# Two state-space blocks on one core: decay rows by DMA broadcast, masked on GpSimd, exponentials in place

## The chip, the cores and the metric

One Trainium2 chip, one core of it. The metric is device time in microseconds, from the first to the last instruction of one execution and the little that lies around it. The kernel before takes 3320.96 us, the median of three runs (3317.16 to 3329.24).

## What is computed

The input is 16 images of 192 channels and 32 x 32 positions. Each image goes through two blocks, each with a group normalisation ahead of it and a residual around it. The first block is a chunked state-space layer: eight chunks of 128 positions, twelve heads of 32 channels. Cut to the part that the change touches:

```python
dA_cs = jnp.cumsum(dt * A, axis=2)                       # per chunk of 128 positions and head
Lmat = jnp.exp(dA_cs[:, :, :, None, :] - dA_cs[:, :, None, :, :])
att = jnp.einsum('bcihn,bcjhn->bcijh', Ch, Bh) * Lmat * dtc[:, :, None, :, :]
att = jnp.where(causal[None, None, :, :, None], att, 0.0)
y_intra = jnp.einsum('bcijh,bcjhp->bcihp', att, xc)
```

The second block is a selective scan over the 1024 positions, with 192 channels by 16 states:

```python
h = jnp.exp(d_t[..., None] * A) * h + (d_t * x_t)[..., None] * b_t[:, None, :]
y_t = jnp.einsum('bdn,bn->bd', h, c_t)
```

## The kernel before

**Passes and slots.** The program is a row of passes, one for each image. In a pass the second block of image b runs beside the first block of image b+1. A pass has 48 slots, and every engine's code is written out slot by slot: what an engine does in slot s, and in which order, is fixed by hand, and engines meet at semaphores alone. The first pass has only a first block (image 0), the last only the end of a second block.

**Second block.** In slot s the kernel works on unit s (32 channels by 4 states on 128 partitions, half the positions). ScalarE makes the decay exponentials (`decay`, L993) some slots ahead, into the three-deep ring `dec` or into a free PSUM bank (`decay_bank` says which units get a bank). VectorE makes `wr` (L1279) and runs the scan (L1292). GpSimd multiplies the scanned states by C into `hc` (`states_by_c`, L782) and in the first half copies the carry (L785). TensorE sums `hc` over the states (`sum_states`).

**First block.** Slots 2 to 12 make the projections and the convolution. From slot 13 (SSD_AT) on, chunk c takes two slots: its first stage is slot 13 + 2c, and its stages run up to nine slots later, so several chunks are under way at once. `chunk_at(s, k)` gives the chunk that is at stage k in slot s. For chunk c:

- `rows` on TensorE (L1421 and the matmul behind it): for each of three groups of four heads, four transposing matmuls spread the cumulative sums along the free axis of a PSUM bank, and a matmul of `identb` and `maskneg` adds -1e30 above the diagonal. Group 0 stands at stage 0, groups 1 and 2 at stage 1. Banks 6 and 7 serve the groups in turn.
- `exp_rows` on ScalarE (L877): four activations for each group, from the bank into `att` (one of two buffers, `c % 2`). Group 0 at stage 1, groups 1 and 2 at stage 2, with `yzt` (L916), the scaled and transposed output of chunk c-2, between them.
- `transposed_x` on TensorE (stage 1, L1435 and L1436), copied by ScalarE into `xtok` (L929), multiplied by GpSimd (`scaled_x`, L741).
- `attention` on VectorE (stage 2, L1158): `att` times the product of B and C in bank 4 (`b_by_c`, which waits for `yzt` because it writes that bank).
- `chunk_output`, `output_by_token`, `from_state`, `own_state` and `gate` on TensorE, the layer normalisation on VectorE (L1147 to L1151), its reciprocal root on GpSimd (`layer_rstd`, L748 and L750), its application on ScalarE (L933), the output projection (`projected`) and the residual.

The order on TensorE within a chunk's two slots is: `b_by_c`, `own_state`, `gate`, `output_by_token`, `projected`, then `sum_states`, `transposed_x`, `from_state`, `chunk_output`, `transposed_y`.

The lines on GpSimd that the change extends:

```python
def first_block(n, s):
    c = chunk_at(s, 5)
    if c >= 0:
        layer_rstd(n, c)
    c = chunk_at(s, 1)
    if c >= 0:
        if c < NCH - 1:
            scaled_x(n, c)
```

Of the kernel before, what the change touches and what calls it, by code (L numbers as in the profile page):

```python
# [17 lines left out]
ALU = mybir.AluOpType  # L18
# [60 lines left out]
SSD_LAST = 9  # L79
PRE_AT = SSD_AT + 2 * (NCH - 1) + SSD_LAST  # L80
# [56 lines left out]

def decay_bank(i):

    if i < FRONT_UNITS:  # L140
        return (0, 1, None, None)[i % 4]
    if i >= 38:
        return i % 2
    return 6 + i % 2 if 31 <= i < 36 else None
# [39 lines left out]
def build(nc, scratch, x_d, inw_d, cw_d, cb_d, dtb_d, alog0_d, d0_d, nw_d, nb_d, outw_d,  # L184
          wp_d, bp_d, alog1_d, d1_d, dtb1_d, wo_d, bo_d, out_d):
    with ExitStack() as ctx:  # L186
# [16 lines left out]
        ROW_BANKS = (6, 6, 7)  # L203
# [110 lines left out]

        bc_d = nc.dram_tensor("bc_rows", (2, S1, 2, HALF), F32, kind="Internal").ap()
# [50 lines left out]
        row_ps = sig("row_ps", NCH * NRB)  # L366
# [120 lines left out]
        def _(sp):  # L487
# [122 lines left out]

            def shifted_copies(n, u, scan):
# [17 lines left out]
            def traffic(b, par, scan, end, first, load_next):  # L629
                for s in range(SLOTS):  # L630
# [51 lines left out]
        def _(pool):  # L682
# [15 lines left out]
            for t in (ident, identb, maskneg):  # L698
                made_before(nc.gpsimd.memset(t[:, :], 0.0))
# [16 lines left out]
            made_before(nc.gpsimd.affine_select(out=maskneg[:, :], in_=maskneg[:, :], compare_op=ALU.is_ge,  # L716
                                                fill=MASKED, base=0, pattern=[[1, P]], channel_multiplier=-1))
# [26 lines left out]

            def layer_rstd(n, c):
# [59 lines left out]
        def _(act):  # L805
# [62 lines left out]
            def exp_rows(n, c, r):  # L868

                act.wait_ge(row_ps.sem, row_ps.at(n, NRB * c + r + 1))  # L870
                if r == 0 and c == 0:
                    act.wait_ge(ncs_ready.sem, ncs_ready.at(n, 1))
                if r == 0 and c >= 2:
                    act.wait_ge(y_ps.sem, y_ps.at(n, c - 1))
                for k in range(HPB):
                    h = HPB * r + k
                    ins = nc.scalar.activation(att[:, c % 2, h, :], bank[ROW_BANKS[r]][:, k * Q:(k + 1) * Q], ACT.Exp,  # L877
                                               bias=ncs[:, c, h:h + 1])
                ins.then_inc(row_exp.sem, 1)

            def first_block(n, s, step, par, last, again):
# [19 lines left out]
                if s == 6:  # L901
# [3 lines left out]
                    nc.scalar.activation(wend[:, :, :], wend[:, :, :], ACT.Exp).then_inc(wexp_ready.sem, 1)  # L905
                c = chunk_at(s, 2)
# [16 lines left out]
                if c >= 0:  # L923
                    exp_rows(n, c, 0)
# [6 lines left out]
                if c >= 0:  # L931
                    act.wait_ge(lmr_ready.sem, lmr_ready.at(n, c + 1))
                    nc.scalar.activation(y0[:, c % 2, :], y0[:, c % 2, :], ACT.Identity, bias=lmr[:, c % 2:c % 2 + 1],  # L933
                                         scale=lrs[:, c % 2:c % 2 + 1]).then_inc(ynorm_ready.sem, 1)
                for k in range(K_ALL):
# [42 lines left out]
            def decay(n, i, prev, first):  # L978
# [8 lines left out]
                if first and i == 31:  # L987
                    act.wait_ge(row_exp.sem, row_exp.at(n + 1, NRB * NCH))
                if first and i == 38:
                    act.wait_ge(gated.sem, gated.at(n + 1, NCH))  # L990
                if first and i == 39:
# [338 lines left out]
        def _(pe):  # L1330
# [185 lines left out]
            def first_block(n, s, again):  # L1516
                for k, at in enumerate(FILL_AT):
# [18 lines left out]
                c = chunk_at(s, 0)  # L1536
                if c >= 0:
                    if c == 0:
                        pe.wait_ge(csum_ready.sem, csum_ready.at(n, 1))
                        pe.wait_ge(conv_done.sem, conv_done.at(n, 2 * len(CONV_ORDER)))  # L1540
                    if c >= 1:
                        pe.wait_ge(row_exp.sem, row_exp.at(n, NRB * c - 1))
                    rows(n, c, 0)
# [9 lines left out]
                if c >= 0:  # L1553
                    transposed_x(n, c)
                    if c >= 1:
                        from_state(n, c)
                    pe.wait_ge(row_exp.sem, row_exp.at(n, NRB * c + 1))
                    rows(n, c, 1)
# [160 lines left out]
```

## Time and profile before

| what | value |
|---|---|
| runs | 3317.16, 3320.96, 3329.24 us |
| profiled execution, span | 3318.1 us |
| median of the runs less that span | 2.9 us |
| busy share TensorE, VectorE, ScalarE, GpSimd | 83%, 82%, 58%, 55% |
| mean granted TensorE clock | 0.918 of full speed |
| moved by DMA | 290.89 MB |

A busy share is a mean over stages with different limits. The trace is read here by stages: the eight chunks of the first block of the image that is worked on between 876 and 962 us stand for all of them.

### The profile page before, as it was taken

The page shows a single profiled execution, that of the slowest core. Times are in us where ns is not written, and L with a number is a line of the kernel's source. Part 1 is how long each engine was busy: PE and PEld are TensorE (multiplying, and loading weights), DVE is VectorE, ACT ScalarE, POOL GpSimd, SP SyncE. Part 2 cuts the span into 40 slices and gives each one's busy share as a digit, 9 for nine tenths or more (in the row PEclk, how much of TensorE's full clock was granted, in tenths as well). Part 3 has the DMA queues.
Part 4 walks back from the last instruction along what each step waited for, and adds up shares of the span by engine and source line. Part 5 has one row for each costly group of instructions (what it writes and reads, how often), then busy time and mean ns, then how long its engine had stood idle before and what let it go on. Part 6 is the DMA issues. An engine that isn't in the chain of part 4 may idle for free. (4 is left out here: it accounts for less than half of the span.)

```text
span 3318.1 us, 60972 instructions
## 1 busy us (share of the span) xinstructions
PE 2745.2 (83%) x20064; PEld 1384.3 (42%) x20064; DVE 2732.5 (82%) x4350; ACT 1935.1 (58%) x4169; POOL 1813.3 (55%) x1620
## 2 busy tenths in 40 slices
PE   2878888888888888888888888889788888888855
PEld 1444535354352634435253453535345353533510
DVE  1358979888897988889888898988889798888987
ACT  1647475574747657475664747556474755747442
POOL 2116555564655556465555655556565555646576
PEclk8989899998989989899998999989898998989966
DMA  1123141422414142141423315152231414224131
GB/s 37 41 75 95 49 141 55 135 82 75 115 51 135 60 123 95 49 136 50 127 74 101 102 45 150 39 143 74 88 105 48 140 55 138 80 68 118 45 111 55
DMA packets 107438, 290.89 MB, mean 88 GB/s; under 512 B 26605, under 2 KB 28249, under 8 KB 107097
## 3 DMA queue, kind: packets, MB, share of 16 engines
q1 hardware_dynamic: 107096, 286.70, 28.9%
q8 instruction: 170, 2.79, 0.4%
q14 instruction: 172, 1.40, 0.2%
HBM read 181.83 MB, written 39.85 MB: 67 GB/s over the span
## 5 line engine op out<-in xcount | busy, mean ns | idle before, releaser
L782 POOL TENSOR_TENSOR hc<-hst,bcrep 128x512 f32<-128x512 f32 x768 | 1185.7, 1544 | 771.7 <-DVE hst L1292 751.2
L1341 PE MATMUL bank<-hc,sel 128*32 128x512 f32 x1536 | 441.9, 660 | 158.3 <-POOL hc L782 158.3
L1292 DVE TENSOR_TENSOR_SCAN hst<-dec,wr 128x512 f32<-128x512 f32 x320 | 501.9, 1569 | 49.1 <-ACT dec L993 30.4
L1279 DVE TENSOR_TENSOR wr<-durep,bcrep 128x512 f32<-128x512 f32 x768 | 514.0, 669 | 6.0 <-DMA bcrep<-bc_rows 6.0
L993 ACT ACTIVATE bank<-durep,aneg 128x512 f32<-128x512 f32 x304 | 209.1, 689 | 439.8 <-DVE hst L1292 380.0
L877 ACT ACTIVATE ssd<-bank,ncs 128x128 f32<-128x128 f32 x1536 | 439.2, 388 | 15.4 <-PE bank L1341 14.9
L993 ACT ACTIVATE dec<-durep,aneg 128x512 f32<-128x512 f32 x464 | 332.6, 730 | 111.8 <-DVE hst L1292 91.2
L1341 PE MATMUL bank<-xna,wt0a 128*128 128x128 f32 (+2 forms) x1024 | 317.0, 402 | 40.3 <-DVE xnb L1100 32.9
L1292 DVE TENSOR_TENSOR_SCAN hst<-bank,carry,wr 128x512 f32<-128x512 f32 x240 | 307.2, 1280 | 12.2 <-ACT bank L993 0.3
L1341 PE MATMUL bank<-ssd,wcv 64*32 64x512 f32 (+1 forms) x6144 | 311.6, 549 | 0.0
L1158 DVE TENSOR_TENSOR ssd<-ssd,bank 128x1536 f32<-128x1536 f32 x128 | 224.5, 1754 | 97.4 <-PE bank L1341 56.5
L741 POOL TENSOR_TENSOR ssd<-ssd,wend 128x384 f32<-128x384 f32 x112 | 175.0, 1562 | 198.0 <-ACT ssd L929 198.0
L748 POOL TENSOR_TENSOR lrs<-lve,neghalf 128x1 f32<-128x1 f32 x128 | 92.4, 722 | 338.8 <-DVE lve L1151 338.8
L1421 PE MATMUL bank<-ident,csum 128*128 128x128 f32 x1536 | 245.4, 283 | 26.4 <-ACT ssd L877 21.2
L929 ACT COPY ssd<-bank 128x512 f32<-128x512 f32 x128 | 75.3, 588 | 305.3 <-PE bank L1436 305.3
L785 POOL COPY carry<-hst 128x1 f32<-128x1 f32 x384 | 248.7, 648 | 0.0
L1341 PEld LDWEIGHTS bank<-xna,wt0a 128*128 128x128 f32 (+1 forms) x1024 | 176.6, 205 | 169.7 <-issue 86.1
L1421 PEld LDWEIGHTS bank<-ident,csum 128*128 128x128 f32 x1536 | 170.9, 138 | 134.8 <-issue 64.2
L1341 PE MATMUL bank<-ssd,wo 128*128 128x128 f32 (+1 forms) x1536 | 215.4, 283 | 7.2 <-DVE x1b L1172 7.2
L1341 PE MATMUL bank<-ssd 128*32 128x128 f32 (+1 forms) x3296 | 213.6, 294 | 0.0
L1341 PEld LDWEIGHTS bank<-hc,sel 128*32 128x32 f32 x1536 | 58.4, 111 | 361.0 <-POOL hc L782 235.7
L1292 DVE TENSOR_TENSOR_SCAN hst<-dec,carry,wr 128x512 f32<-128x512 f32 x144 | 196.0, 1361 | 2.2
(194 smaller groups left out, 4862.7 us busy)
## 6 DMA issues: line engine op xcount, KB each, us to landing
durep<-scratch SPq DMA_DIRECT2D x192, 512.0 KB, 3.9
bcrep<-bc_rows SPq DMA_DIRECT2D x128, 512.0 KB, 4.5
ssd<-stage SPq DMA_DIRECT2D x384, 140.4 KB, 2.9
ssd<-bcst SPq DMA_DIRECT2D x128, 74.4 KB, 2.5
xa<-in_x_dram SPq DMA_DIRECT2D x16, 512.0 KB, 3.7
scratch<-u SPq DMA_DIRECT2D x32, 256.0 KB, 2.1
scratch<-delta SPq DMA_DIRECT2D x32, 256.0 KB, 2.4
out_dram<-x1a SPq DMA_DIRECT2D x16, 512.0 KB, 4.9
```

Of the source, the lines that this page charges most:

```text
L741: nc.gpsimd.tensor_tensor(xw[:, c % 2, :].rearrange("p (h d) -> p h d", d=HD), xtok[:, c % 2, 0:DI].rearrange("p (h d) -> p h d", d=HD), b ...
L748: nc.gpsimd.tensor_tensor(lrs[:, k], lve[:, k], neghalf[:, 0:1], ALU.pow).then_inc(lrs_ready.sem, 1)
L782: nc.gpsimd.tensor_tensor(hc[:, i % CRING, :], hst[:, i % HRING, :], bcrep[:, g, 1, :], ALU.mult).then_inc(hc_ready.sem, 1)
L785: nc.gpsimd.tensor_copy(carry[:, i:i + 1], hst[:, i % HRING, HALF - 1:HALF]).then_inc(carried.sem, 1)
L877: ins = nc.scalar.activation(att[:, c % 2, h, :], bank[ROW_BANKS[r]][:, k * Q:(k + 1) * Q], ACT.Exp, bias=ncs[:, c, h:h + 1])
L929: nc.scalar.copy(xtok[:, c % 2, :], bank[B_XY][:, :]).then_inc(xt_copied.sem, 1)
L993: nc.scalar.activation(decay_of(i), durep[:, j % SLOTS_DU, 0, :], ACT.Exp, scale=aneg1[:, g * NB + k:g * NB + k + 1]).then_inc(decay_ready ...
L1158: nc.vector.tensor_tensor(a, a, bc(bank[B_CBT][:, 0:Q].unsqueeze(1), [P, NH, Q]), ALU.mult).then_inc(att_ready.sem, 1)
L1279: nc.vector.tensor_tensor(wr[:, i % WRING, :], durep[:, j % SLOTS_DU, 1, :], bcrep[:, g, 0, :], ALU.mult).then_inc(w_made.sem, 1)
L1292: nc.vector.tensor_tensor_scan(hst[:, i % HRING, :], decay_of(i), wr[:, i % WRING, :], carry[:, g:g + 1] if hf else 0.0, ALU.mult, ALU.add ...
L1341: return nc.tensor.matmul(out, lhsT, rhs, start=start, stop=stop, skip_group_check=True)
L1421: nc.tensor.matmul(ps[:, k * Q:(k + 1) * Q], bc(csum[:, 0, c, h:h + 1], [P, P]), ident[:, :], start=(k == 0), stop=False, is_transpose=Tru ...
```

## The change

The transposing matmuls, the mask matmul and the constants `identb` and `maskneg` go. In their place:

- TensorE transposes the cumulative sums of all chunks and heads once for an image (96 rows of 128), ScalarE copies them to `rowt`, and a DMA stores them in HBM (`keep_decay_rows`).
- For each chunk a DMA reads its 1536 values back, broadcast to all 128 partitions, into `att[c % 2]` (`read_decay_rows`, 768 KB written). For chunks 0 and 1 it is issued in slot 10; for chunk c from 2 on in slot 13 + 2c, once chunk c-2's `chunk_output` is done.
- GpSimd masks the 128 x 1536 block in place with one `affine_select` (`masked_rows`), in stage 1, behind `layer_rstd` of chunk c-2 and `scaled_x` of chunk c.
- ScalarE takes the exponentials in place in `att`. Group 0 moves behind the copy of `xtok` and the application of the layer normalisation in the same slot.
- Banks 6 and 7, no longer used by rows, take the decays of two units in three from unit 11 to 35 (before: units 31 to 35 only); unit 10 uses bank 3.

```diff
-    return 6 + i % 2 if 31 <= i < 36 else None
+    if i == BANKED - 1:
+        return 3
+    return (6, 7, None)[(i - BANKED) % 3] if BANKED <= i < BANKED_END else None
...
+            def keep_decay_rows(n):
+
+                sp.wait_ge(rowt_ready.sem, rowt_ready.at(n, 1))
+                sp.dma_start(rows_d.rearrange("c (h t) -> (c h) t", t=Q), rowt[0:NCH * NH, :]).then_inc(row_kept.sem, 16)
+
+            def read_decay_rows(n, c):
+
+                if c == 0:
+                    sp.wait_ge(row_kept.sem, row_kept.at(n, 16))
+                if c >= 2:
+                    sp.wait_ge(y_ps.sem, y_ps.at(n, c - 1))
+                sp.dma_start(att[:, c % 2, :, :].rearrange("p h q -> p (h q)"),
+                             rows_d[c, :].partition_broadcast(P)).then_inc(row_read[c % 2].sem, 16)
...
+            def masked_rows(n, c):
+
+                a = att[:, c % 2, :, :]
+                nc.gpsimd.affine_select(out=a, in_=a, compare_op=ALU.is_ge, fill=MASKED, base=0,
+                                        pattern=[[0, NH], [1, Q]], channel_multiplier=-1).then_inc(row_masked.sem, 1)
...
             def first_block(n, s):
+                if chunk_at(s, 1) == NCH - 1:
+                    rows_landed(n, NCH - 1)
                 c = chunk_at(s, 5)
                 if c >= 0:
                     layer_rstd(n, c)
                 c = chunk_at(s, 1)
                 if c >= 0:
                     if c < NCH - 1:
+                        rows_landed(n, c)
                         scaled_x(n, c)
+                    masked_rows(n, c)
...
             def exp_rows(n, c, r):
-                act.wait_ge(row_ps.sem, row_ps.at(n, NRB * c + r + 1))
+                if r == 0:
+                    act.wait_ge(row_masked.sem, row_masked.at(n, c + 1))
...
-                    ins = nc.scalar.activation(att[:, c % 2, h, :], bank[ROW_BANKS[r]][:, k * Q:(k + 1) * Q], ACT.Exp,
-                                               bias=ncs[:, c, h:h + 1])
+                    ins = nc.scalar.activation(att[:, c % 2, h, :], att[:, c % 2, h, :], ACT.Exp, bias=ncs[:, c, h:h + 1])
...
-            def rows(n, c, r):
-
-                ps = bank[ROW_BANKS[r]]
-                for k in range(HPB):
-                    h = HPB * r + k
-                    nc.tensor.matmul(ps[:, k * Q:(k + 1) * Q], bc(csum[:, 0, c, h:h + 1], [P, P]), ident[:, :],
-                                     start=(k == 0), stop=False, is_transpose=True, skip_group_check=True)
-                mm(ps[:, :].rearrange("p (h q) -> p h q", q=Q), identb[:, :],
-                   bc(maskneg[:, :].unsqueeze(1), [P, HPB, Q]), False, True).then_inc(row_ps.sem, 1)
+            def decay_rows(n):
+
+                pe.wait_ge(csum_ready.sem, csum_ready.at(n, 1))
+                w = NCH * NH
+                nc.tensor.transpose(bank[B_CSUM][0:w, 2 * w:2 * w + P], csum[:, 0, :, :].rearrange("p c h -> p (c h)"),
+                                    ident[:, :]).then_inc(rowt_ps.sem, 1)
```

On ScalarE, in the middle of the eight chunks of an image, the order before is this (`bank3` to `dec` are the copy of `xtok` and the decay, L933 the layer normalisation; the first row begins the exponentials of group 0, the last but one those of group 1):

```order
L877 ACTIVATE ssd<-bank6,ncs 128x128 [waits y_ps,row_ps]
...
L927 REGISTER_ALU [waits xt_ps]
L929 COPY ssd<-bank3 128x512 [waits state_ps,xw_ready]
L933 ACTIVATE ssd<-ssd,lmr,lrs 128x384 [waits lmr_ready]
L986 REGISTER_ALU
L993 ACTIVATE dec<-durep,aneg1 128x512 [waits scanned]
...
L877 ACTIVATE ssd<-bank6,ncs 128x128 [waits row_ps]
...
L916 ACTIVATE ssd<-bank4,nbc,nwc 128x128 [waits yt_ps]
```

With the change the same place reads:

```order
L969 REGISTER_ALU [waits xt_ps]
L971 COPY ssd<-bank3 128x512 [waits state_ps,xw_ready]
L975 ACTIVATE ssd<-ssd,lmr,lrs 128x384 [waits lmr_ready]
L918 ACTIVATE ssd<-ssd,ncs 128x128 [waits row_masked]
L918 ACTIVATE ssd<-ssd,ncs 128x128 x3
L1031 REGISTER_ALU
L1040 ACTIVATE dec<-durep,aneg1 128x512 [waits scanned]
L918 ACTIVATE ssd<-ssd,ncs 128x128 x4
L959 ACTIVATE ssd<-bank4,nbc,nwc 128x128 [waits yt_ps]
```

Group 0 stood ahead of the copy of `xtok` and waited for TensorE's rows; it now stands behind the copy and the normalisation, and waits for GpSimd's mask.

On GpSimd, at the same place, the order before is this (`lrs` and `lmr` are the layer normalisation of chunk c-2, the product with `wend` is `scaled_x` of chunk c):

```order
L748 TENSOR_TENSOR lrs<-lve,neghalf 128x1 [waits lve_ready]
L750 TENSOR_TENSOR lmr<-lnm,lrs 128x1 [waits lrs_ready]
L736 REGISTER_ALU
L740 REGISTER_ALU [waits xt_copied]
L741 TENSOR_TENSOR ssd<-ssd,wend 128x384 [waits state_ps]
L774 REGISTER_ALU
L782 TENSOR_TENSOR hc<-hst,bcrep 128x512 [waits y_sum_ps,scanned]
L785 COPY carry<-hst 128x1
```

With the change:

```order
L786 TENSOR_TENSOR lrs<-lve,neghalf 128x1 [waits lve_ready]
L788 TENSOR_TENSOR lmr<-lnm,lrs 128x1 [waits lrs_ready]
L775 REGISTER_ALU
L764 REGISTER_ALU [waits row_read0]
L768 ISA [waits xt_copied]
L769 TENSOR_TENSOR ssd<-ssd,wend 128x384 [waits state_ps]
L780 AFFINE_SELECT ssd<-ssd 128x1536
L816 REGISTER_ALU
```

The `affine_select` stands behind `scaled_x` of its own chunk, and the next `hc` behind it.

## Rows read from the trace of the kernel before

**Rows 1.** The page, part 1: busy us, share of the span, instructions

```profile
PE 2745.2 (83%) x20064; PEld 1384.3 (42%) x20064; DVE 2732.5 (82%) x4350; ACT 1935.1 (58%) x4169; POOL 1813.3 (55%) x1620
```

**Rows 2.** Stretches: length, PE, PEld, DVE, ACT, POOL busy us, clock, DMA share, GB/s

```profile
914.00:956.00 42.00, 38.89 (x330) 27.40 (x328) 40.27 (x81) 26.10 (x73) 22.57 (x22) 1.00 0.15 51
...
155.00:165.00 10.00, 8.63 (x78) 6.76 (x78) 6.45 (x16) 5.66 (x17) 1.77 (x3) 1.00 0.01 2
...
965.00:972.00 7.00, 4.22 (x23) 4.11 (x24) 5.02 (x9) 3.09 (x6) 3.71 (x4) 0.76 0.00 0
```

**Rows 3.** Timeline, VectorE, attention of chunks 0, 2, 6 and 7: start, us

```profile
882.54 1.75 DVE L1158 TENSOR_TENSOR ssd<-ssd,bank 128x1536 f32<-128x1536 f32 x1 [2.73 <-PE bank L1341]
...
901.35 1.75 DVE L1158 TENSOR_TENSOR ssd<-ssd,bank 128x1536 f32<-128x1536 f32 x1 [1.32 <-ACT ssd L877]
...
943.01 1.75 DVE L1158 TENSOR_TENSOR ssd<-ssd,bank 128x1536 f32<-128x1536 f32 x1 [0.16 <-ACT ssd L877]
...
954.46 1.75 DVE L1158 TENSOR_TENSOR ssd<-ssd,bank 128x1536 f32<-128x1536 f32 x1 [0.30 <-ACT ssd L877]
```

**Rows 4.** Timeline, ScalarE, one chunk from copy to copy

```profile
927.17 0.59 ACT L929 COPY ssd<-bank 128x512 f32<-128x512 f32 x1 [3.44 <-PE bank L1436]
...
928.29 0.72 ACT L993 ACTIVATE dec<-durep,aneg 128x512 f32<-128x512 f32 x1
928.92 1.12 ACT L877 ACTIVATE ssd<-bank,ncs 128x128 f32<-128x128 f32 x4
930.26 1.16 ACT L916 ACTIVATE ssd<-bank,nbc,nwc 128x128 f32<-128x128 f32 x3 [0.22 <-PE bank L1489]
...
932.92 1.18 ACT L877 ACTIVATE ssd<-bank,ncs 128x128 f32<-128x128 f32 x4
937.54 0.59 ACT L929 COPY ssd<-bank 128x512 f32<-128x512 f32 x1 [3.44 <-PE bank L1436]
```

**Rows 5.** Timeline, TensorE, the same chunk: `b_by_c`, and the last of `transposed_x`

```profile
931.56 0.46 PE L1341 MATMUL bank<-cs_,bs 128*128 128x128 f32 x2 [0.60 <-ACT ssd L916]
...
937.10 0.27 PE L1436 MATMUL bank<-ident,bs 128*128 128x128 f32 x1
```

**Rows 6.** Groups of instructions over the whole span: the transposing matmuls of `rows`

```profile
L1421 PE MATMUL bank<-ident,csum 128*128 128x128 f32 x1536 | 245.4, 283 | 26.4 <-ACT ssd L877 21.2 <-ACT xs L837 5.2
```

**Rows 7.** Timeline, GpSimd: `scaled_x` alone and beside a scan, and the end of `layer_rstd`

```profile
879.87 0.83 POOL L741 TENSOR_TENSOR ssd<-ssd,wend 128x384 f32<-128x384 f32 x1 [4.54 <-ACT ssd L929]
...
927.91 1.62 POOL L741 TENSOR_TENSOR ssd<-ssd,wend 128x384 f32<-128x384 f32 x1 [1.16 <-ACT ssd L929]
...
936.92 0.19 POOL L750 TENSOR_TENSOR lmr<-lnm,lrs 128x1 f32<-128x1 f32 x1
```

**Rows 8.** Timeline, GpSimd, the setup: a memset and two kinds of select

```profile
11.40 1.38 POOL L709 MEMSET wcv<- 128x1536 f32 x1
...
13.82 0.29 POOL L714 TENSOR_SCALAR_AFFINE_SELECT upper<-upper 128x128 f32<-128x128 f32 x1
...
14.62 0.96 POOL L721 TENSOR_SCALAR_AFFINE_SELECT ga<-ga 128x258 f32<-128x258 f32 x1
```

**Rows 9.** Timeline, ScalarE: an activation of 512 columns from SBUF to SBUF

```profile
825.08 0.61 ACT L967 ACTIVATE ssd<-delta 128x512 f32<-128x512 f32 x1
```

**Rows 10.** Timeline, TensorE, `transposed_y` amid the chunks and behind the last

```profile
940.10 0.49 PE L1489 MATMUL bank<-ident,ssd 128*128 128x128 f32 x3
...
967.77 0.90 PE L1489 MATMUL bank<-ident,ssd 128*128 128x128 f32 x3 [2.94 <-ACT ssd L933]
```

**Rows 11.** DMA issues of `durep`: count, KB each, us to landing

```profile
durep<-scratch SPq DMA_DIRECT2D x192, 512.0 KB, 3.9
```

**Rows 12.** Timeline, VectorE and GpSimd: operations of 96 columns, and `hc` beside one

```profile
842.81 0.26 DVE L1105 SCALAR_TENSOR_TENSOR dtu<-dtu,dte 128x96 f32<-128x96 f32 x1
...
845.28 1.63 POOL L782 TENSOR_TENSOR hc<-hst,bcrep 128x512 f32<-128x512 f32 x1 [2.45 <-DVE hst L1292]
...
845.70 1.27 DVE L1187 TENSOR_SCALAR dtl<-dt 128x96 f32<-128x96 f32 x1
```

More of the change, by code:

```diff
@@ L365, in build @@
         cb_ps = sig("cb_ps", NCH)
-        row_ps = sig("row_ps", NCH * NRB)
+        rowt_ps = sig("rowt_ps", 1)
+        rowt_ready = sig("rowt_ready", 1)
+        row_kept = sig("row_kept", 16)
+        row_read = [sig(f"row_read{k}", 16 * NCH // 2) for k in range(2)]
+        row_masked = sig("row_masked", NCH)
         row_exp = sig("row_exp", NCH * NRB)
@@ L657, in traffic @@
                                 shifted_copies(b + 1, u, scan)
+                        if s == ROWS_AT + 2:
+                            keep_decay_rows(b + 1)
+                        if s == ROWS_AT + 3:
+                            read_decay_rows(b + 1, 0)
+                            read_decay_rows(b + 1, 1)
+                        c = chunk_at(s, 0)
+                        if c >= 2:
+                            read_decay_rows(b + 1, c)
                 if first:
@@ L697, in _ @@
             pool.wait_ge(s_const, 1)
-            for t in (ident, identb, maskneg):
-                made_before(nc.gpsimd.memset(t[:, :], 0.0))
+            made_before(nc.gpsimd.memset(ident[:, :], 0.0))
             made_before(nc.gpsimd.memset(gb[CB_:P, :], 0.0))
@@ L905, in first_block @@
                     nc.scalar.activation(wend[:, :, :], wend[:, :, :], ACT.Exp).then_inc(wexp_ready.sem, 1)
+                if s == ROWS_AT:
+                    act.wait_ge(rowt_ps.sem, rowt_ps.at(n, 1))
+                    nc.scalar.copy(rowt[0:NCH * NH, :], bank[B_CSUM][0:NCH * NH, 2 * NCH * NH:2 * NCH * NH + P]).then_inc(rowt_ready.sem, 1)
                 c = chunk_at(s, 2)
@@ L934, in first_block @@
                                          scale=lrs[:, c % 2:c % 2 + 1]).then_inc(ynorm_ready.sem, 1)
+                c = chunk_at(s, 1)
+                if c >= 0:
+                    exp_rows(n, c, 0)
                 for k in range(K_ALL):
@@ L986, in decay @@
                     act.wait_ge(scanned.sem, scanned.at(n, free + 1))
-                if first and i == 31:
-                    act.wait_ge(row_exp.sem, row_exp.at(n + 1, NRB * NCH))
-                if first and i == 38:
+                if first and i == BANKED - 1:
+                    act.wait_ge(rowt_ready.sem, rowt_ready.at(n + 1, 1))
+                if first and i in (BANKED, BANKED + 1):
+                    act.wait_ge(conv_done.sem, conv_done.at(n + 1, 6))
+                if first and i == TAIL_UNITS:
                     act.wait_ge(gated.sem, gated.at(n + 1, NCH))
-                if first and i == 39:
+                if first and i == TAIL_UNITS + 1:
                     act.wait_ge(x1_ready.sem, x1_ready.at(n + 1, 2 * NCH))
@@ L1516, in first_block @@
             def first_block(n, s, again):
+                scan = again is not None
                 for k, at in enumerate(FILL_AT):
@@ L1527, in first_block @@
                         conv(n, u)
+                if s == ROWS_AT:
+                    decay_rows(n)
                 if s == 6:
@@ L1553, in first_block @@
                 if c >= 0:
-                    transposed_x(n, c)
+                    transposed_x(n, c, scan)
                     if c >= 1:
                         from_state(n, c)
-                    pe.wait_ge(row_exp.sem, row_exp.at(n, NRB * c + 1))
-                    rows(n, c, 1)
                 if chunk_at(s, 3) >= 0:
                     chunk_output(n, chunk_at(s, 3))
-                if c >= 0:
-                    if c >= 1:
-                        pe.wait_ge(row_exp.sem, row_exp.at(n, NRB * c))
-                    rows(n, c, 2)
                 if chunk_at(s, 5) >= 0:
@@ L1657, in run @@
                     if scan:
-                        if first and s == END_AT[0]:
-                            pe.wait_ge(row_exp.sem, row_exp.at(b + 1, NRB * NCH))
                         if s == END_AT[0]:
-                            pe.wait_ge(scanned.sem, scanned.at(b, 36))
+                            pe.wait_ge(scanned.sem, scanned.at(b, BANKED_END))
                     if first:
```

35 lines of the change are left out of this document (13 added, 22 removed).

## The prediction

> **What bounds the kernel now.** The page's engine line comes first: TensorE and VectorE are both near 83% busy [rows 1], which names no bound. The view by stretches then shows the eight chunks of the first block with VectorE busy 40.27 and TensorE 38.89 of 42 us [rows 2]. That reads as a VectorE bound, but image 0 has no scan beside it, its VectorE is busy only 6.45 of 10 us [rows 2], and TensorE is again the busy one. So I looked for a chain that closes on itself, in the timeline of ScalarE and TensorE.
>
> It is there. ScalarE copies `xtok` at 927.17, makes the decay at 928.29, group 1 of the exponentials at 928.92 and `yzt` at 930.26, done at 931.42 [rows 4]. TensorE's `b_by_c` has waited 0.60 us for that and starts at 931.56; its fixed order leads to the end of `transposed_x` at 937.37 [rows 5]; ScalarE has waited 3.44 us for that and copies the next `xtok` at 937.54 [rows 4]. Each waits for the other: 4.25 (ScalarE) + 0.14 + 5.81 (TensorE) + 0.17 = 10.37 us for a chunk. The reader is to see that ScalarE's 3.44 us of rest lie ahead of the copy, and that group 0 of the next chunk (932.92) runs inside them, free of charge.
>
> **What the change takes away.** Per chunk twelve transposing matmuls (283 ns each, 1536 in all [rows 6]) and three mask matmuls. Group 0's stand ahead of `b_by_c`, which waits for ScalarE anyway; groups 1 and 2 stand ahead of `transposed_y`, for which `yzt` waited 0.22 us [rows 4]. So TensorE's relief is worth between nothing and 0.22 us of a chunk; I take nothing, as it lies in TensorE's waits.
>
> **What it puts into the loop.** The exponentials of chunk c now need the mask, the mask stands behind `scaled_x` of chunk c on GpSimd, and that needs the copy of `xtok`. And `yzt`, which closes the loop, stands behind groups 0 and 1. From the start of the copy to the end of `yzt`, term by term:
>
> - the copy, 0.59, and 0.15 to the start of `scaled_x` (927.76 to 927.91) [rows 4, 7];
> - `scaled_x`: 0.83 alone, 1.62 beside a scan that reads `dec` [rows 7]. Two such scans in three now read a bank; I take 1.2;
> - the mask, 128 x 1536. No row has it. A select of 128 columns took 0.29 us, of which the start may be as much as the 0.19 of a one-column `lmr` [rows 7, 8]: all start gives 12 x (0.29 - 0.19) + 0.19 = 1.4, no start gives 12 x 0.29 = 3.5. The memset of the same 1536 columns took 1.38, and the select of 258 columns in rows of six 0.96, which by columns makes 5.7 [rows 8]. The new one has rows of 128, so the 0.29 row is nearest: 2.5, with 1.4 and 5.7 as the ends;
> - 0.1 to wake ScalarE; group 0, 1.2; the decay, 0.63 (928.29 to 928.92); group 1, 1.2; `yzt`, 1.16 [rows 4]. A group from a bank took 1.12 to 1.18 [rows 4]. From SBUF, 512 columns took 0.61 where the copy from a bank took 0.59 [rows 4, 9], so 0.02 each, hence 1.2 for four.
>
> Together 8.73 us where there were 4.25: **+4.48**, and the loop goes from 10.37 to 14.85 us.
>
> The Trainium skill, "VectorE: DVE Perf Modes", section on the TRN2 errata, says that a ScalarE operation pays more to start from SBUF than from PSUM: 224 against 172 cycles at 1.2 GHz. By that, an estimate, the eight activations of groups 0 and 1 cost 0.35 us more, and the total would be some 30 us above mine. The row shows 0.02, not 0.043, for one.
>
> **The image, chunk by chunk.** Attention of chunks 0, 2, 6 and 7 starts at 882.54, 901.35, 943.01 and 954.46 [rows 3].
>
> - Chunk 0: `scaled_x` ends at 880.70 [rows 7]; then mask 2.5, 0.1, three groups of 1.2, the decay 0.63 and 0.05 give 887.6, less 1.1 for four matmuls no longer ahead of it [rows 6]: 3.9 us later than before.
> - Chunks 1 and 2: chunk 1 has no `yzt` and no TensorE stretch, 0.63 + 0.59 + 0.15 + 1.2 + 2.5 + 0.1 + 1.2 + 0.63 + 1.2 + 1.2 = 9.4; chunk 2 a full loop, 14.85. Together 24.25 where 18.81 passed: 5.4.
> - Chunks 3 to 6: 4 x 14.85 = 59.4 where 41.66 passed: 17.7.
> - Chunk 7 has no `scaled_x`; its mask follows `lmr`, which ends at 937.11, 0.43 ahead of the copy [rows 4, 7]: 14.85 - 0.59 - 0.15 - 1.2 - 0.43 = 12.5 where 11.45 passed: 1.0.
>
> That is 28.0 us an image, 448 for 16 (image 0 taken like the others).
>
> **The clock.** TensorE now rests from `transposed_y` until `yzt` is done, some 6 us of every loop. After a rest of 2.94 us the same three matmuls took 0.90 where they took 0.49 amid the chunks [rows 10], and the granted clock of that stretch was 0.76 on average, where it is 1.00 amid the chunks [rows 2]: its lower level, 1.2 GHz, for part of it. At that level the 5.81 us of TensorE cost 0.84 x 5.81 = 4.9 more; at 2.4 GHz nothing. I take 1.7, a third, for chunks 3 to 7: 5 x 1.7 x 16 = 136.
>
> **What costs nothing, and what covers it.** VectorE needs 40.27/42 x 10.37 = 9.94 us a chunk [rows 2], and so rests 4.9 us in the new loop: faster scans from the banks of units 11 to 30, and waits of VectorE for GpSimd, vanish in that. GpSimd's `hc` behind the mask comes 2.5 us later; the scan needs it three units on, the state sums on TensorE come after `yzt`. If that cover went, each would cost up to 2.5 us of a chunk. SyncE issues nine more DMAs an image: a store and eight broadcasts of 768 KB, by size 1.5 x 3.9 = 5.9 us each [rows 11]. That for chunk c is issued once `chunk_output` of c-2 is done, just behind `transposed_x` of c-1; the mask of c comes a loop later, so some 9 us are spare. Behind SyncE's new wait stand reads of `durep` and `bcrep`, which are issued three slots or more ahead of use. The transposition, its copy and the store, in slots 7 to 9, and the first reads, in slot 10, have until slot 14.
>
> **The sum.** 3318.1 + 448 + 136 = 3902 for the profiled execution; the median of the runs is 2.9 above its span: **3905 us**, 17.6% slower.
>
> **The rivals.**
>
> - *The clock holds* at its upper level: 3905 - 136 = 3769. For it: image 0 keeps 1.00 with TensorE at 8.63 of 10 us [rows 2]; against it, the rest is twice as long as the one in rows 10. Chance 0.20.
> - *The whole TensorE stretch runs at the lower level*: 3.2 us more in five chunks, 256: 4161. Chance 0.13.
> - *The mask goes by the 258-column row*, 5.7: 3.2 x 8 x 16 = 410 more: 4315. Chance 0.12.
> - *The wait is hidden.* If mask and exponentials found room in ScalarE's 3.44 us, VectorE's 9.94 us would bound, 0.43 below the loop: 55 less, 3266. It turns on whether they can end before `yzt` without moving it: more than 4.48 us of slack between copy and `yzt`. The rows show none. Chance 0.05, 0.03 of it faster by over 0.5% (about what a measurement of this kernel can tell from no change), 0.02 within.
> - *GpSimd holds VectorE.* Hidden as above, but each mask keeps VectorE's two-input operations out: an operation of 96 columns took 1.27 us and ended with GpSimd's `hc`, where another took 0.26 [rows 12]. Then 9.94 + 2.5 = 12.4 a chunk, 2.1 more: 3586. The Trainium skill, "SBUF — State Buffer", section "Who interferes with whom", says it as a rule: a VectorE operation with two SBUF inputs and a GpSimd operation that reads SBUF exclude each other for a whole instruction. By that rule the row agrees. Chance 0.03.
> - *The rows land late*, and the mask waits some 5 us more in six chunks: 480, 4385. Only if SyncE's queue eats the 9 spare us. Chance 0.03.
>
> That leaves 0.44 for the forecast. **The range**, 3640 to 4300, takes in the clock at either level and the mask from its lower end (with the full clock, 3769 - 141 = 3628) nearly to its upper. Faster 0.03, same 0.02, slower 0.95.
>
> **What would show it.** Right: attention to attention some 15 to 17 us amid the chunks; the first exponential of a chunk waiting for the select; the select at 2.5 us; TensorE waiting some 6 us for `yzt`, with a clock below 1.00 there. Wrong: 10 us a chunk (the loop is not the one I read); the select waiting for a DMA; or the time coming from slots outside the chunks.

## The result and the profile after

The changed kernel takes 3850.32 us, the median of four runs (3847.47 to 3852.42); the kernel before took 3320.27 beside it. The ratio is 1.159 (95% interval 1.157 to 1.161), so 530 us or 15.9% slower, inside the range. The profiled execution has a span of 3845.7 us and a mean granted clock of 0.813.

The page of the changed kernel: first the engine line (it answers to [rows 1]), then two groups of instructions (busy us, mean ns of one, and the idle time ahead of them with what ended it), then the DMA issues of the rows (count, KB each, us to landing).

```profile
PE 2792.9 (73%) x18160; PEld 1400.8 (36%) x18160; DVE 2721.0 (71%) x4350; ACT 1982.3 (52%) x4185; POOL 1896.8 (49%) x1744
...
L918 ACT ACTIVATE ssd<-ssd,ncs 128x128 f32<-128x128 f32 x1536 | 483.8, 390 | 297.5 <-POOL ssd L780 297.5
...
L1205 DVE TENSOR_TENSOR ssd<-ssd,bank 128x1536 f32<-128x1536 f32 x128 | 224.4, 1753 | 437.8 <-ACT ssd L918 437.8
...
ssd<-decay_rows SPq DMA_DIRECT2D x128, 768.0 KB, 4.2
```

TensorE and VectorE have both fallen to little over 70% of a longer span at nearly the busy time of before (2792.9 and 2721.0 us now, 2745.2 and 2732.5 in [rows 1]): they do not do more, they wait more. ScalarE's exponentials waited 297.5 us for the select on GpSimd, and VectorE's attention 437.8 us for the exponentials. The rows landed in 4.2 us (estimated at 5.9 from [rows 11]), and no wait of GpSimd for them stands in the list of waits.

One loop of the changed kernel, amid the chunks. The timeline of ScalarE, from copy to `yzt` (it answers to [rows 4]):

```profile
1285.26 0.59 ACT L971 COPY ssd<-bank 128x512 f32<-128x512 f32 x1 [6.79 <-PE bank L1482]
1285.74 0.71 ACT L975 ACTIVATE ssd<-ssd,lmr,lrs 128x384 f32<-128x384 f32 x1
1289.15 1.28 ACT L918 ACTIVATE ssd<-ssd,ncs 128x128 f32<-128x128 f32 x4 [2.70 <-POOL ssd L780]
1290.33 0.67 ACT L1040 ACTIVATE bank<-durep,aneg 128x512 f32<-128x512 f32 x1
1290.94 1.26 ACT L918 ACTIVATE ssd<-ssd,ncs 128x128 f32<-128x128 f32 x4
1292.11 1.13 ACT L959 ACTIVATE ssd<-bank,nbc,nwc 128x128 f32<-128x128 f32 x3
```

GpSimd in the same loop:

```profile
1286.00 1.61 POOL L769 TENSOR_TENSOR ssd<-ssd,wend 128x384 f32<-128x384 f32 x1 [1.17 <-ACT ssd L971]
1287.57 1.54 POOL L780 TENSOR_SCALAR_AFFINE_SELECT ssd<-ssd 128x1536 f32<-128x1536 f32 x1
```

TensorE in the same loop (it answers to [rows 5]):

```profile
1276.86 0.77 PE L1388 MATMUL bank<-cs_,bs 128*128 128x128 f32 x2 [6.42 <-ACT ssd L959]
...
1284.82 0.27 PE L1482 MATMUL bank<-ident,bs 128*128 128x128 f32 x1
...
1293.39 0.77 PE L1388 MATMUL bank<-cs_,bs 128*128 128x128 f32 x2 [6.15 <-ACT ssd L959]
```

This is the loop that the prediction drew. The copy starts at 1285.26, `scaled_x` follows it, the mask follows `scaled_x`, the exponentials follow the mask, and `yzt` ends at 1293.24: 7.98 us where there were 4.25. TensorE rested 6.15 us for that. Its stretch just ahead of the copy, from `b_by_c` to the end of `transposed_x`, came behind a rest of 6.42 us and took 1276.86 to 1285.09, 8.23 us where [rows 5] have 5.81.

For the comparisons below, the time from one attention product to the next (the starts of all 128 on VectorE, means over images 1 to 14, in us; chunks 2 to 6 are four loops):

| kernel | 0 to 1 | 1 to 2 | 2 to 6 | 6 to 7 | 7 to next image | image |
|---|---|---|---|---|---|---|
| before | 7.66 | 11.23 | 41.56 | 11.44 | 124.30 | 196.2 |
| changed | 8.03 | 13.32 | 65.93 | 15.00 | 128.58 | 230.9 |
| e5, TensorE kept busy | 8.08 | 13.55 | 57.66 | 12.60 | 127.99 | 219.9 |
| e1, mask first | 7.74 | 11.74 | 49.39 | 14.45 | 126.30 | 209.6 |
| e8, `yzt` first | 8.00 | 12.45 | 49.27 | 11.88 | 127.56 | 209.2 |
| e2, mask and group 0 first | 8.50 | 11.37 | 42.16 | 11.52 | 126.07 | 199.6 |
| e4, old banks | 9.71 | 14.26 | 65.78 | 14.51 | 131.14 | 235.4 |
| e11, e2 with two masks early | 7.79 | 11.45 | 41.83 | 12.45 | 125.36 | 198.9 |

### The profile page after: what moved, and what is told of

Its sections match the earlier page's. It is cut to its first block and busy times, and to the rows that moved or that the text cites. A ratio compares the mean times of both kernels' runs of the same rounds, so it can differ in the third digit from the quotient of the medians.

```text
span 3845.7 us, 57041 instructions
## 1 busy us (share of the span) xinstructions
PE 2792.9 (73%) x18160; PEld 1400.8 (36%) x18160; DVE 2721.0 (71%) x4350; ACT 1982.3 (52%) x4185; POOL 1896.8 (49%) x1744
## 5 line engine op out<-in xcount | busy, mean ns | idle before, releaser
L918 ACT ACTIVATE ssd<-ssd,ncs 128x128 f32<-128x128 f32 x1536 | 483.8, 390 | 297.5 <-POOL ssd L780 297.5
L1205 DVE TENSOR_TENSOR ssd<-ssd,bank 128x1536 f32<-128x1536 f32 x128 | 224.4, 1753 | 437.8 <-ACT ssd L918 437.8
L1040 ACT ACTIVATE bank<-durep,aneg 128x512 f32<-128x512 f32 x512 | 349.5, 685 | 331.8 <-DVE hst L1339 275.0
L1388 PE MATMUL bank<-cs_,bs 128*128 128x128 f32 x256 | 87.7, 441 | 461.0 <-ACT ssd L959 461.0
L1388 PE MATMUL bank<-ssd 128*32 128x128 f32 (+1 forms) x3296 | 286.7, 329 | 46.4 <-POOL ssd L769 25.0
L1339 DVE TENSOR_TENSOR_SCAN hst<-dec,wr 128x512 f32<-128x512 f32 x160 | 259.3, 1621 | 80.5 <-ACT dec L1040 70.1
L1388 PEld LDWEIGHTS bank<-xna,wt0a 128*128 128x128 f32 (+1 forms) x1024 | 242.2, 276 | 200.9 <-issue 133.1
L1339 DVE TENSOR_TENSOR_SCAN hst<-bank,wr 128x512 f32<-128x512 f32 x224 | 272.1, 1215 | 15.5 <-issue 7.8
L1040 ACT ACTIVATE dec<-durep,aneg 128x512 f32<-128x512 f32 x256 | 182.1, 717 | 102.0 <-DVE hst L1339 95.3
L1388 PEld LDWEIGHTS bank<-ssd,wo 128*128 128x128 f32 (+1 forms) x1536 | 212.3, 195 | 35.2 <-DVE x1b L1219 13.0
L1388 PE MATMUL bank<-xnb,wtz 128*128 128x128 f32 x768 | 220.3, 385 | 0.0
```

Source lines behind the costliest of these rows:

```text
L918: ins = nc.scalar.activation(att[:, c % 2, h, :], att[:, c % 2, h, :], ACT.Exp, bias=ncs[:, c, h:h + 1])
L1040: nc.scalar.activation(decay_of(i), durep[:, j % SLOTS_DU, 0, :], ACT.Exp, scale=aneg1[:, g * NB + k:g * NB + k + 1]).then_inc(decay_ready ...
L1205: nc.vector.tensor_tensor(a, a, bc(bank[B_CBT][:, 0:Q].unsqueeze(1), [P, NH, Q]), ALU.mult).then_inc(att_ready.sem, 1)
L1339: nc.vector.tensor_tensor_scan(hst[:, i % HRING, :], decay_of(i), wr[:, i % WRING, :], carry[:, g:g + 1] if hf else 0.0, ALU.mult, ALU.add ...
L1388: return nc.tensor.matmul(out, lhsT, rhs, start=start, stop=stop, skip_group_check=True)
```

## The experiments

Theory: the mask and the exponentials lie in the loop between ScalarE's copy and `yzt`, and TensorE's rest then lowers its clock. Rivals: the rows land late; GpSimd and VectorE shut each other out; the longer stretch of TensorE comes from waits inside it, not from the clock; the banks matter.

**The mask ahead of `scaled_x` (e1).** On GpSimd the mask of a chunk is moved ahead of `layer_rstd` and `scaled_x`; a one-column product in front of it carries the wait for the rows.

```diff
+                c = chunk_at(s, 1)
+                if c >= 0:
+                    rows_landed(n, c)
+                    nc.gpsimd.tensor_tensor(idle[:, c:c + 1], neghalf[:, 0:1], neghalf[:, 0:1], ALU.mult)
+                    masked_rows(n, c)
                 c = chunk_at(s, 5)
                 if c >= 0:
                     layer_rstd(n, c)
...
-                    masked_rows(n, c)
```

> GpSimd's mask of a chunk stands ahead of layer_rstd and scaled_x in the same slot, so it needs only the landed rows and no copy of xtok; ScalarE's order is that of the changed kernel (group 0 behind the copy and the normalisation). Loop theory (the mask sits in the loop between ScalarE's copy and yzt): copy 0.59, norm 0.6, group 0 1.28, decay 0.63, group 1 1.26, yzt 1.13 make 5.5 us from the start of the copy to the end of yzt, where the changed kernel has 7.98 and the one before 4.25; a loop of some 11.5 us without the cost of the clock, 10.4 to 12.5 with part of it, attention to attention; the whole 3400 to 3500 us. Rival, the rows land late: the mask then waits for the DMA wherever it stands, and the time stays near 3850. Rival, GpSimd's mask keeps VectorE out of SBUF: the mask runs as long as before, VectorE loses the same 1.6 us a chunk, and the time stays above 3600.

Measured: 3525.63 us, ratio to before 1.063 (1.060 to 1.065). The move gives back 325 of the 530 us. That is 26 us over the upper end of the expectation. Its timeline, ScalarE:

```profile
994.28 0.59 ACT L972 COPY ssd<-bank 128x512 f32<-128x512 f32 x1 [3.98 <-PE bank L1483]
994.76 0.71 ACT L976 ACTIVATE ssd<-ssd,lmr,lrs 128x384 f32<-128x384 f32 x1
995.37 1.26 ACT L919 ACTIVATE ssd<-ssd,ncs 128x128 f32<-128x128 f32 x4
...
998.80 1.13 ACT L960 ACTIVATE ssd<-bank,nbc,nwc 128x128 f32<-128x128 f32 x3
```

The exponentials wait for nothing now, and from copy to end of `yzt` pass 5.65 us (5.5 expected). The rivals of late rows and of GpSimd shutting VectorE out both asked for 3600 us or more, and fall. The miss is TensorE: its rest is still 3.82 us, and in this loop its stretch took 7.45 us (986.66 to 994.11), which makes 13.5 us. The mean of the four loops is 12.3, at granted clocks of 0.80 to 0.95 in images 1 to 14. In image 0, without a scan beside it, the clock was 0.98 and the loops took 9.81 us.

**Group 0 back ahead of the copy as well (e2).** The edit against e1:

```diff
                 c = chunk_at(s, 1)
                 if c >= 0:
+                    exp_rows(n, c, 0)
                     act.wait_ge(xt_ps.sem, xt_ps.at(n, c + 1))
...
-                c = chunk_at(s, 1)
-                if c >= 0:
-                    exp_rows(n, c, 0)
```

> As e1_mask_first, and ScalarE's group 0 of the exponentials stands again ahead of its wait for the transposed chunk, as in the kernel before. Loop theory: copy to end of yzt is 4.3 us again, the loop 10.0 to 10.4 us, VectorE's 9.94 us of work a chunk nearly the bound: 3250 to 3330 us, so level with the kernel before or up to 2% faster. Rival, rows late: group 0 then waits for rows and mask, and holds the copy behind it, 3500 or more. Rival, GpSimd's mask and VectorE exclude each other: 9.94 + 1.6 = 11.5 us a chunk, 3450 to 3500.

Measured: 3358.53 us, ratio to before 1.012 (1.010 to 1.014): another 167 us back, but 28 us over the upper end of the expectation, and not faster than before. The timelines of ScalarE, VectorE and GpSimd:

```profile
946.49 1.26 ACT L919 ACTIVATE ssd<-ssd,ncs 128x128 f32<-128x128 f32 x4
947.80 0.59 ACT L973 COPY ssd<-bank 128x512 f32<-128x512 f32 x1
...
951.15 1.14 ACT L960 ACTIVATE ssd<-bank,nbc,nwc 128x128 f32<-128x128 f32 x3
...
942.88 1.75 DVE L1204 TENSOR_TENSOR ssd<-ssd,bank 128x1536 f32<-128x1536 f32 x1 [0.17 <-ACT ssd L919]
...
944.10 1.55 POOL L781 TENSOR_SCALAR_AFFINE_SELECT ssd<-ssd 128x1536 f32<-128x1536 f32 x1
```

The mask runs while ScalarE and GpSimd rest, and group 0 ends just ahead of the copy. From copy to end of `yzt` pass 4.49 us. VectorE works without a gap to speak of: attention to attention is 10.06 us from 932.82 to 942.88, with 9.75 us of work in it. Not every loop is that short. TensorE's timeline, the same two matmuls at the head of two loops of e2:

```profile
919.92 0.77 PE L1387 MATMUL bank<-cs_,bs 128*128 128x128 f32 x2 [2.47 <-ACT ssd L960]
...
931.67 0.46 PE L1387 MATMUL bank<-cs_,bs 128*128 128x128 f32 x2 [2.21 <-ACT ssd L960]
```

Here they took 0.77 us behind a rest of 2.47 us and 0.46 behind one of 2.21, and the loop that begins with the slow ones took 11.75 us (921.07 to 932.82), at a granted clock of 0.91. The length of the rest alone does not decide it: in the next image the same two matmuls took 0.46 us behind the same rest of 2.47 us. The mean of the four loops is 10.54, and the images fall into two groups. In eight of images 1 to 14 the granted clock of the four loops is 1.00, and they took 41.1 us together (41.8 in one), where the kernel before took 41.4 to 41.7 at 1.00; in the other six it is 0.92 or 0.96, and they took 43.1 to 44.4. So over chunks 2 to 6 e2 falls clearly behind the kernel before only where its clock is lower. Before the change transposing matmuls stood ahead of `b_by_c`, and the rest there was 0.60 us [rows 5].

So the two places in the orders, GpSimd's and ScalarE's, hold 492 of the 530 us. Moving ScalarE's group 0 alone was not tried: with the mask behind `scaled_x` it would wait for work that itself waits for the copy behind it.

**`yzt` first, GpSimd as changed (e8).**

```diff
-                c = chunk_at(s, 2)
-                if c >= 0:
-                    exp_rows(n, c, 1)
                 c = chunk_at(s, 6)
...
                     ins.then_inc(yt_made.sem, 1)
                 c = chunk_at(s, 2)
                 if c >= 0:
-                    exp_rows(n, c, 2)
+                    for r in range(3):
+                        exp_rows(n, c, r)
...
-                c = chunk_at(s, 1)
-                if c >= 0:
-                    exp_rows(n, c, 0)
```

> The changed kernel with one change of ScalarE's order: yzt of a chunk stands ahead of all three groups of exponentials; group 0 goes with groups 1 and 2 behind it. GpSimd's order is that of the changed kernel, so the mask still waits for the copy and scaled_x. Loop theory (the mask costs because yzt stands behind the exponentials that wait for it): copy to end of yzt is copy 0.59, normalisation 0.6, the transposition 0.7, yzt 1.13 and small gaps, 3.3 us where the changed kernel has 7.98; the loop is then 9.4 to 10.4 us and VectorE's 9.94 us of work the bound: 3310 to 3450, by what the clock takes. Rival, the mask holds attention itself (VectorE's wait for the exponentials is the loop): copy to end of exponentials and attention stay as they are, and the time stays within 1% of 3850.

Measured: 3508.93 us, ratio 1.056 (1.054 to 1.058): 341 us back with the mask where the change put it, but 59 over the upper end. The timeline of ScalarE, then VectorE's attention and GpSimd's `lrs` between:

```profile
978.22 3.61 ACT L918 ACTIVATE ssd<-ssd,ncs 128x128 f32<-128x128 f32 x12 [0.39 <-POOL ssd L780]
...
986.40 0.71 ACT L973 ACTIVATE ssd<-ssd,lmr,lrs 128x384 f32<-128x384 f32 x1 [0.77 <-POOL lmr L788]
...
988.54 1.16 ACT L956 ACTIVATE ssd<-bank,nbc,nwc 128x128 f32<-128x128 f32 x3
989.59 3.60 ACT L918 ACTIVATE ssd<-ssd,ncs 128x128 f32<-128x128 f32 x12
...
981.96 1.75 DVE L1200 TENSOR_TENSOR ssd<-ssd,bank 128x1536 f32<-128x1536 f32 x1 [1.83 <-ACT ssd L918]
...
985.32 0.78 POOL L786 TENSOR_TENSOR lrs<-lve,neghalf 128x1 f32<-128x1 f32 x1 [2.58 <-DVE lve L1193]
```

The mask is out of the loop (a wait of 0.39 us, then none), but in this part another one closes: twelve exponentials, attention, the layer normalisation of the chunk before behind it on VectorE, `lrs` on GpSimd, its application, the transposition, `yzt`, and the next twelve. That is 11.37 us (978.22 to 989.59), more than VectorE's 9.94. The mean of the four loops is 12.3, at a granted clock of 0.82 to 0.90, so the clock takes its part here too. The expectation had not counted that attention holds back the normalisation for which `yzt` waits.

**Both orders (e9).** 

> Both: GpSimd's mask ahead of layer_rstd and scaled_x, and yzt ahead of the exponentials. Loop theory: neither order holds the other any more; VectorE's 9.94 us bound a chunk, 3280 to 3360, level with the version with mask and group 0 first (3358) or below it, and near the kernel before (3320). Rival, ScalarE is too full in a row (yzt, three groups, two decays 7 us ahead of the copy): the copy comes late and a loop takes 11 us or more, 3450.

Measured: 3460.94 us, ratio 1.042 (1.041 to 1.044). That is near the rival's figure, but not by its mechanism: ScalarE is not too full, it waits 2.60 us for TensorE ahead of the copy at 972.06 and then, ahead of the normalisation, 0.77 for `lmr`. Attention follows attention after 11.27 us (968.97 to 980.24): the loop of e8 again. The mean of the four is 12.0, at a granted clock of 0.81 to 0.90.

**TensorE kept busy in its rest (e5).**

```diff
                     transposed_y(n, chunk_at(s, 5))
+                    if c >= 0:
+                        if chunk_at(s, SSD_LAST) >= 0:
+                            pe.wait_ge(x1_ready.sem, x1_ready.at(n, 2 * (chunk_at(s, SSD_LAST) + 1)))
+                        for _ in range(20):
+                            mm(bank[B_OUT][:, 3 * P:4 * P], ident[:, :], ident[:, :], True, True)
```

> The changed kernel with twenty more 128x128 matmuls, identity by identity, into a spare part of a bank, put into the rest of TensorE after the transposition of y: added work, outputs unchanged. Theory: TensorE's stretch from b_by_c to the transposed chunk takes 8.2 us in the changed kernel where it took 5.81, because the clock is granted at its lower level after the rest of 6 us; with the rest filled the granted clock stays higher and the stretch goes back to some 6 us: 2.2 us in each of five or six chunks of 16 images, 180 to 210 us less, so 3640 to 3670. Rival, the longer stretch comes from waits inside it and not from the clock: no change, 3850, or the added matmuls make it longer (up to 3950).

Measured: 3675.67 us, ratio to before 1.107 (1.105 to 1.109), 6 us over the upper end of the expectation: work that does nothing makes the changed kernel 175 us faster. The view by stretches over four loops (length, PE, PEld, DVE, ACT, POOL busy, granted clock, DMA share, GB/s), of the changed kernel:

```profile
1262.00:1327.00 65.00, 38.68 (x258) 27.82 (x256) 41.60 (x78) 27.50 (x74) 30.32 (x29) 0.76 0.26 89
```

and of e5:

```profile
768.50:824.90 56.40, 48.00 (x420) 38.03 (x419) 41.43 (x78) 28.07 (x76) 30.99 (x29) 1.00 0.30 103
```

TensorE's timeline of one of these loops in e5:

```profile
795.63 0.46 PE L1388 MATMUL bank<-cs_,bs 128*128 128x128 f32 x2 [1.29 <-ACT ssd L959]
...
801.17 0.27 PE L1482 MATMUL bank<-ident,bs 128*128 128x128 f32 x1
...
803.73 4.73 PE L1388 MATMUL bank<-ident 128*128 128x128 f32 x40
```

The clock is 1.00, all 2.4 GHz, where the changed kernel has a mean of 0.76, with 1.2 GHz for part of the stretch. (Over chunks 2 to 6 of images 1 to 14 it is 0.97 or 1.00 here, 0.73 to 0.79 in the changed kernel.) `b_by_c` to the end of `transposed_x` is 795.63 to 801.44, 5.81 us, to the hundredth that of [rows 5]. The stretch of the changed kernel shows no wait inside it either. So its 2.42 us more are the clock; over the chunks 2 to 6 the table has 2.1 us a chunk for it, over 6 to 7 it has 2.4. What is left of the change, 355 us, lies in the main in the loop (16.1 of 23.7 us an image, by the table).

**A second select ahead of the mask (e3).**

```diff
+                nc.gpsimd.affine_select(out=twin[:, :, :], in_=twin[:, :, :], compare_op=ALU.is_ge, fill=MASKED, base=0,
+                                        pattern=[[0, NH // 2], [1, Q]], channel_multiplier=-1)
                 nc.gpsimd.affine_select(out=a, in_=a, compare_op=ALU.is_ge, fill=MASKED, base=0,
```

> The changed kernel plus one select of 128x768 on a spare tile ahead of each mask: added work, outputs unchanged. Loop theory: each chunk longer by the duration of that select, some 0.8 us, in 8 chunks of 16 images: 3850 + 102 = 3950 us (3920 to 4000). Rival, the mask is covered by other waits (rows or TensorE decide): no change, 3850.

Measured: 3947.11 us, ratio 1.189 (1.187 to 1.191), 97 us above the changed kernel: 0.76 us a chunk. Its group of instructions:

```profile
L782 POOL TENSOR_SCALAR_AFFINE_SELECT twin<-twin 128x768 f32<-128x768 f32 x128 | 128.7, 1005 | 0.0
```

Three quarters of the 128.7 us come through to the end. The mask is on the path, with little cover.

**The old banks (e4).**

```diff
-    if i == BANKED - 1:
-        return 3
-    return (6, 7, None)[(i - BANKED) % 3] if BANKED <= i < BANKED_END else None
+    return 6 + i % 2 if 31 <= i < BANKED_END else None
```

> The changed kernel with the decays of only the last units 31 to 35 in banks, as before the change; units 11 to 30 in SBUF again. Loop theory: VectorE rests some 5 us a chunk, so the slower scans vanish in that: 3850, within 0.5%. Rival, the banks matter (they bring scaled_x down, or cost ScalarE): the scaled_x of GpSimd beside more scans from SBUF costs 0.3 us a chunk more, 3890; or a gain if the banks cost ScalarE something.

Measured: 3928.32 us, ratio 1.183 (1.181 to 1.185): 78 us or 2.0% slower than the changed kernel. Both forecasts miss: with the old banks the kernel is slower, and by more than the rival said. In e4, the timeline of GpSimd and VectorE behind chunk 0:

```profile
1028.87 3.52 POOL L778 TENSOR_SCALAR_AFFINE_SELECT ssd<-ssd 128x1536 f32<-128x1536 f32 x1
...
1029.18 1.20 DVE L1335 TENSOR_TENSOR_SCAN hst<-dec,wr 128x512 f32<-128x512 f32 x1
1030.32 0.65 DVE L1322 TENSOR_TENSOR wr<-durep,bcrep 128x512 f32<-128x512 f32 x1
```

and the same place of the changed kernel:

```profile
1011.45 1.55 POOL L780 TENSOR_SCALAR_AFFINE_SELECT ssd<-ssd 128x1536 f32<-128x1536 f32 x1
...
1011.75 1.20 DVE L1339 TENSOR_TENSOR_SCAN hst<-bank,wr 128x512 f32<-128x512 f32 x1
```

Beside a scan that reads its decay from SBUF the select took 3.52 us, beside one that reads a bank 1.55. The table has 2.6 us of the image there (chunks 0 to 2), some 40 of the 78 us in all, and 2.6 between the images. Those lie, by the traces, mostly in a stretch some 41 to 55 us behind the attention of chunk 7, where ScalarE waits for TensorE's projections: from 42 to 48 us the granted clock was 0.88 to 0.91 in ten of images 1 to 14 of e4, and 1.00 in all of the changed kernel. No run shows that the banks cause this. For the part in the chunks, the mechanism is the one that the prediction quoted from the Trainium skill, "SBUF — State Buffer", section "Who interferes with whom", against VectorE; here it holds GpSimd, and the traces agree: 1.97 us more, by 1.85 of the two VectorE operations with two SBUF inputs. The select is the one that is held although its record starts 0.31 us ahead of the scan's.

**Towards a version that beats both (e10 to e12).** e2 with e5's matmuls (e10); e2 with the mask of chunk 1 directly behind that of chunk 0 (e11); both (e12). The edit of e11 against e2:

```diff
-                c = chunk_at(s, 1)
-                if c >= 0:
+                c0 = chunk_at(s, 1)
+                for c in (0, 1) if c0 == 0 else (c0,) if c0 > 1 else ():
```

> The version with mask and group 0 first (3358.5 us) plus the twenty added matmuls in TensorE's rest (added work, outputs unchanged). If what is left of its 1.2% over the kernel before comes from the lower clock in some chunks (11.8 us now and then where 10.1 is the rule), it falls by 10 to 30 us, to 3330 to 3350. If the rest of 2.2 us is too short for them, they delay b_by_c and it is slower, up to 3400. If the clock has nothing to do with it, no change.

> The version with mask and group 0 first (3358.5 us), with the mask of chunk 1 directly behind that of chunk 0, in GpSimd's rest of 5.6 us ahead of scaled_x. ScalarE waits 1.85 us for that mask now, and chunk 0 to chunk 1 takes 8.50 us where it took 7.66 before: 0.84 us an image, 13 us in 16: 3345. Rival, the rows of chunk 1 or another wait set it: no change, 3358.

> Both of these edits together: the sum of what each gives, 3320 to 3345 by the first theories; no better than the better of the two if they share one cause.

Measured: e10 3557.3 us (ratio 1.071, 1.069 to 1.073), e11 3345.36 (1.007, 1.005 to 1.009), e12 3540.85 (1.066, 1.065 to 1.067). e11 gives the 13 us that were worked out, 11 of them between chunks 0 and 1 (0.71 us an image); the rest is a balance of gains and losses elsewhere in the table. It is the best of the versions with the change, and 0.7% slower than the kernel before. e10 is a miss of size, and e12 misses its forecast for the same reason. TensorE and VectorE there:

```profile
1002.64 4.73 PE L1387 MATMUL bank<-ident 128*128 128x128 f32 x40
...
1007.70 1.75 DVE L1204 TENSOR_TENSOR ssd<-ssd,bank 128x1536 f32<-128x1536 f32 x1 [2.10 <-PE bank L1387]
```

The added matmuls take 4.73 us and the rest in e2 was 2.2, so attention now waits 2.10 us for TensorE. They paid in e5, where the rest was some 6 us. So e10 does not tell the rivals on the clock apart; the two groups of images in e2 do.

## Why the prediction held, and which steps did not

**The loop: right.** What waits for what is as drawn, e1, e2 and e8 each break it at another place, and e5 measures it without the clock: 14.11 us (782.67 to 796.78, attention to attention; 14.4 in the mean of the four) where 14.85 were worked out.

**The terms in it: two sizes off, of opposite signs.** The mask was taken at 2.5 and took 1.54 (mean 1.68): the step "the 0.29 row is nearest" failed, and its own lower end, 1.4, was close. The memset of the same 1536 columns (1.38, [rows 8]) was the nearest one, and the 258-column select with its rows of six said nothing about rows of 128. `scaled_x` was taken at 1.2, as the scan beside it would read a bank; it took 1.61 in the loop shown, beside such a scan and VectorE's `wr`. The exponentials were right: the record of a group of four from SBUF has 1.28, but the next operation started 1.18 behind it, where 1.2 was taken. Eight in one row of the timeline took 2.43, where eight from a bank took 2.20 before the change: 0.029 us each. That lies between the 0.02 from [rows 9] and the estimate of 0.043 by the Trainium skill, "VectorE: DVE Perf Modes", section on the TRN2 errata. From copy to `yzt` 7.98 us passed, 8.73 were forecast.

**The image: most of it right, chunks 1 and 2 too dear.** By e5, against before: chunks 0 to 2 2.7 us (5.4 forecast), 2 to 6 16.1 (17.7), 6 to 7 1.2 (1.0), and 3.7 in the interval from chunk 7 to the next chunk 0, where 3.9 were put on the late chunk 0. (The 1.1 us taken off there for four matmuls are too much: in the timeline of before four in a row take 0.60 to 0.65, as their records overlap.) By the starts of VectorE's scans that delay does arise just ahead of chunk 0's attention, in a stretch that grew from 16.6 us to 20.6. Together 23.7 us an image, 28.0 forecast; in the whole run 355 us, where 448 were forecast.

**The clock: right in kind, too small.** 1.7 us a chunk were taken, a third of 4.9; the runs showed 2.1 to 2.4, nearly half of it, and 175 us where 136 were forecast. The two errors, 93 too much and 39 too little, make the 55 us by which 3905 missed. That they partly cancel is luck.

**What costs nothing: one step wrong.** "Faster scans from the banks of units 11 to 30 [...] vanish in that" fails. Amid the chunks VectorE's rest does cover VectorE's own gain (65.78 us in e4, 65.93 in the changed kernel); what the step left out is that a scan with two SBUF inputs also stretches GpSimd's mask, which is on the path. That is behind some 40 of the 78 us in e4; for the others the cause stays open. The changed kernel has this gain already: with the old banks it would stand at 3928. The step that took nothing for the matmuls that went holds in the changed kernel, where TensorE rests anyway; e2 suggests, without a run that puts them back, that without them the clock falls in some loops. The DMAs cost nothing, as forecast.

**The rivals.** The clock did not hold, and it was not low throughout. The select was not 5.7. The wait was not hidden with these orders. With others (e2) it was, but its time is 3358, not the 3266 of that rival. Even at a clock of 1.00 the four loops take 41.1 us, only some 0.4 less than before where that rival counted 0.43 for each; other loops pay the clock; and the intervals from chunk 0 to 1 and from chunk 7 to the next image are 0.8 and 1.8 us longer than before. e11 takes back the first. Of the 0.7% that is left there, 1.0 us an image lies between chunks 6 and 7, which took 11.2 us in the three images with a granted clock of 0.98 and 12.7 to 12.9 in the eleven with 0.87, and 1.1 us between chunk 7 and the next image, whose cause stays open. GpSimd held VectorE, but at no cost there: in the loop of the changed kernel shown above, the scan that began amid the mask (1288.49) took 1.71 us, the one before it 1.20, and VectorE then still waited 2.73 us for the exponentials. For that rival the prediction misread [rows 12]: the operation that took 1.27 us has one tensor input and the one of 0.26 two, so that row does not show the rule on two SBUF inputs; e4 does. The rows did not come late: no wait for them stands in the trace of the changed kernel. Moved ahead, in e2, the mask of chunk 2 does wait 0.3 to 1.6 us for them in images 2 to 15, but chunk 1 to 2 is only 0.14 us longer there than before.

## What to carry to other kernels

Work that is moved to an idle engine is not free because the engine is: ask what it stands behind in that engine's order and what stands behind its result. Here 492 of 530 us hung on two places, of the select in GpSimd's order and of four exponentials in ScalarE's. When a loop grows by a rest of TensorE, add what the lower clock costs behind the rest. And price a new operation by the row with the same shape of data, even if it is another operation.

## What was not expected of the hardware

A TensorE fed with 4.73 us of useless matmuls in each rest of 6 us kept a granted clock of 0.97 to 1.00 amid the chunks and took 4.5% off the changed kernel's time. A select on GpSimd was stretched beside VectorE operations with two SBUF inputs from 1.55 to 3.52 us, and moving the scan's decay to a PSUM bank freed it. Twenty matmuls of 128 x 128 in f32 stand as 40 rows in the trace and took 4.73 us, 0.24 each.
